# State-space stage: last states copied by ScalarE from two buffers of h, a series of four fitted terms, D * x summed on TensorE

## The diff under test

`h` gets two buffers, and ScalarE instead of VectorE copies its last column, one step later, with a semaphore on which the scan two states on waits. The series has four fitted terms in place of six, so two of its VectorE steps go. D * x enters pY by a matmul of a diagonal matrix `through` with xc at state 0, and `finish` only multiplies pY by z. TensorE's `output` waits on the second of the two `finish` instructions.

```diff
+ATANH = (0.33333208, 0.20010764, 0.14000903, 0.14005993)
-        dB, h = st.sb("dB", [P, KD, TS]), st.sb("h", [P, KD, TS])
+        dB, h = st.sb("dB", [P, KD, TS]), st.sb("h", [P, 2, KD, TS])
+        through = st.sb("through", [P, KD, P])
...
-                def add_state(g, n):
+                def add_state(g, n, par):
                     for k in range(KD):
+                        if n == 0:
+                            pe.matmul(pY[k][:, 0:TS], through[:, k, :], xc[:, par, k, :], start=True, stop=False)
                         pe.wait_ge(state.sem, state_at(g, f"hC{k}"))
-                        pe.matmul(pY[k][:, 0:TS], ident[:, :], hC[:, n % 2, k, :], start=n == 0, stop=n == NSTATE - 1).then_inc(y_made, 1)
+                        pe.matmul(pY[k][:, 0:TS], ident[:, :], hC[:, n % 2, k, :], start=False, stop=n == NSTATE - 1).then_inc(y_made, 1)
                 def output(i):
-                    pe.wait_ge(fin.sem, fin.after(i, "y"))
+                    pe.wait_ge(fin.sem, fin.after(i, "y1"))
...
-                        do(cv[:, :, :], e1[:, :, :], ACT.Copy, scale=1.0 / 13)
+                        do(cv[:, :, :], e1[:, :, :], ACT.Copy, scale=ATANH[3])
...
+                def keep_last(g, n):
+                    act.wait_ge(state.sem, state_at(g, "scan1"))
+                    act.activation(last_h[:, :, n], h[:, n % 2, :, TS - 1], ACT.Copy).then_inc(last_set, 1)
...
                             decay(0, 1 - par)
+                        if n or not first:
+                            keep_last(g - 1, (n - 1) % NSTATE)
...
                     elif at == (13, 0):
-                        series(j, 11, "s13")
+                        series(j, 2, "p3")
                     elif at == (13, 1):
-                        series(j, 9, "s11")
-                    elif at == (13, 2):
-                        series(j, 7, "s9")
+                        series(j, 1, "p2")
                     elif at == (14, 0):
-                        series(j, 5, "s7")
+                        series(j, 0, "p1")
                     elif at == (14, 1):
-                        series(j, 3, "s5")
-                    elif at == (14, 2):
-                        since(j, "s3")
+                        since(j, "p0")
                         do(dve.scalar_tensor_tensor(cv[:, :, :], cv[:, :, :], 1.0, dtx[:, par, :, :], ALU.add, ALU.mult))
...
                     for k in range(KD):
-                        dve.scalar_tensor_tensor(yT[:, k, :], xc[:, par, k, :], dpar[:, k:k + 1], pY[k][:, 0:TS], ALU.mult, ALU.add).then_inc(fin.sem, 1)
-                    dve.wait_ge(fin.sem, fin.after(i, "y1"))
-                    dve.tensor_tensor(yT[:, :, :], yT[:, :, :], z[:, par, :, :], ALU.mult).then_inc(fin.sem, 1)
+                        dve.tensor_tensor(yT[:, k, :], z[:, par, k, :], pY[k][:, 0:TS], ALU.mult).then_inc(fin.sem, 1)
...
                             dve.wait_ge(dA_set, g * KD + (k + 1))
-                            dve.tensor_tensor_scan(h[:, k, :], dA[:, n % 2, k, :], dB[:, k, :], last_h[:, k, n:n + 1], ALU.mult, ALU.add
+                            if not (first and n < 2):
+                                dve.wait_ge(last_set, g - 1)
+                            dve.tensor_tensor_scan(h[:, n % 2, k, :], dA[:, n % 2, k, :], dB[:, k, :], last_h[:, k, n:n + 1], ALU.mult, ALU.add
...
-                            dve.tensor_tensor(hC[:, n % 2, k, :], h[:, k, :], pC[n % 2][:, 0:TS], ALU.mult).then_inc(state.sem, 1)
-                        dve.tensor_copy(last_h[:, :, n], h[:, :, TS - 1]).then_inc(state.sem, 1)
+                            dve.tensor_tensor(hC[:, n % 2, k, :], h[:, n % 2, k, :], pC[n % 2][:, 0:TS], ALU.mult).then_inc(state.sem, 1)
...
+                for k in range(KD):
+                    dve.tensor_scalar(through[:, k, :], ident[:, :], dpar[:, k:k + 1], None, ALU.mult).then_inc(setup, 1)
```

More of the change, by code:

```diff
@@ L1174, in mamba @@
     NT, SUB, BC = NP // TS, TS // TR, 2 * NSTATE
-    setups = 11
+    setups = 13
     with Stage(nc, "mamba") as st:
@@ L1203, in mamba @@
                                 "y_made", "o_made", "o_set", "o_kept", "out_free"))
-        prep = Steps(st.sem("prep"), "c00 c01 c10 c11 c20 c21 c30 c31 tail xc z rest1 rest2 s s11 s9 s7 s5 s3 ln dt dtx")
+        prep = Steps(st.sem("prep"), "c00 c01 c10 c11 c20 c21 c30 c31 tail xc z rest1 rest2 s p2 p1 p0 ln dt dtx")
         acts = Steps(st.sem("acts"), "sT0 sT1 pre0 pre1 z0 z1 x_sig z_sig hi rank mid mid2 lo "
-                                     "dt_abs0 dt_abs1 dt_relu0 dt_relu1 u u_ln u_inv square s13")
-        state = Steps(st.sem("state"), "scan0 scan1 hC0 hC1 last dB0 dB1")
-        fin = Steps(st.sem("fin"), "y0 y1 y")
+                                     "dt_abs0 dt_abs1 dt_relu0 dt_relu1 u u_ln u_inv square p3")
+        state = Steps(st.sem("state"), "scan0 scan1 hC0 hC1 dB0 dB1")
+        fin = Steps(st.sem("fin"), "y0 y1")
+        last_set = st.sem("last_set")
         scatter = Scatter(st, e_dst, e_dst.weight, by_dst)
@@ L1347, in chunk @@
                             prepare(i + 1, 1 - par, n)
-                        add_state(g, n)
+                        add_state(g, n, par)
                 pe.wait_ge(wts, 16 * 9)
@@ L1476, in tap, with series @@
                             do(dve.scalar_tensor_tensor(cv[:, k, :], pre[:, k, t:t + TS], cw[:, k, t:t + 1], cv[:, k, :], ALU.mult, ALU.add))
-                def series(j, odd, before):
-                    since(j, before) if before != "s13" else scalar_has(j, "s13")
-                    do(dve.scalar_tensor_tensor(cv[:, :, :], cv[:, :, :], 1.0 / odd, e1[:, :, :], ALU.add, ALU.mult))
+                def series(j, i, before):
+                    since(j, before) if before != "p3" else scalar_has(j, "p3")
+                    do(dve.scalar_tensor_tensor(cv[:, :, :], cv[:, :, :], ATANH[i], e1[:, :, :], ALU.add, ALU.mult))
                 def prepare(j, par, slot, place):
```

## What the kernel has to compute

```python
def _mamba(xs, ...):                       # xs: nodes x 256, in an order of the nodes
    xc, z = jnp.split(xs @ in_proj_w.T, 2, axis=-1)
    xc = jax.nn.silu(conv4(xc) + conv_b)
    dbc = xc @ x_proj_w.T
    dt = jax.nn.softplus(dbc[:, :16] @ dt_proj_w.T + dt_proj_b)
    Bm, Cm = dbc[:, 16:32], dbc[:, 32:]
    dA = jnp.exp(dt[:, :, None] * -jnp.exp(A_log))
    dBx = (dt * xc)[:, :, None] * Bm[:, None, :]
    # h = dA_t * h + dBx_t ;  y_t = h @ C_t   over all nodes, 16 states per feature
    y = scan(dA, dBx, Cm) + xc * D_param
    return (y * jax.nn.silu(z)) @ out_proj_w.T
```

## Where the time went without the edit

| what | value |
|---|---|
| time, median of 3 | 8769.81 us (8768.77 to 8776.59) |
| profiled execution, its own time / span in the records | 8779.48 us / 8777.8 us |
| the stage in the span: first ScalarE instruction, last ScalarE instruction, first load of the next stage | 2234.86, 3581.44, 3586.90 us |
| busy from 3100 to 3300 us of 200: VectorE / GpSimd / TensorE / ScalarE | 188.13 / 161.16 / 137.57 / 90.14 us |
| VectorE scans, 448 in all | 490.9 us busy |
| GpSimd's 782 scatter DMAs in the stage | 1022.3 us busy |

### One profiled run, no edit

The page is one execution under the profiler, slowest core; times in us unless marked ns, Lnnn a source line. Parts: engine busy times, 40 slices in busy tenths (PEclk is TensorE's granted clock), DMA queues, the critical chain, the costliest instruction groups (busy, mean ns, idle before and its releaser), DMA issues. The chain is left out here.

```text
span 8777.8 us, 111367 instructions
## 1 busy us (share of the span) xinstructions
PE 5217.7 (59%) x16913; PEld 3418.7 (39%) x16914; DVE 5857.5 (67%) x11845; ACT 3431.2 (39%) x10745; POOL 5893.3 (67%) x5946
## 2 busy tenths in 40 slices
PE   0033155656576776577775656666667777677775
PEld 0021044445232333344443444444445444445443
DVE  9989644445699999766666864444446666655556
ACT  0001033333444444588883210000048888533333
POOL 4777777776788888577772117777427777377775
PEclk9999977777777777777777878778877777777777
DMA  1021133333100000344551003333225555354444
GB/s 31 1 20 39 50 105 105 105 105 111 41 10 10 14 10 8 92 133 132 132 132 51 25 29 105 105 105 105 75 80 133 133 133 133 93 134 131 130 130 118
DMA packets 383968, 731.14 MB, mean 83 GB/s; under 512 B 137089, under 2 KB 205074, under 8 KB 383186
## 3 DMA queue, kind: packets, MB, share of 16 engines
q0 software_dynamic: 254432, 564.71, 24.1%
q1 hardware_dynamic: 129394, 164.96, 6.7%
HBM read 672.47 MB, written 56.81 MB: 83 GB/s over the span
## 5 line engine op out<-in xcount | busy, mean ns | idle before, releaser
L730 POOL DMA_INDIRECT pass_g<-tab,pass_stage x3328 | 3167.6, 952 | 1190.8 <-issue 1009.7
L751 PE MATMUL pass_agg<-pass_msg,pass_oh 128*128 128x260 f32 (+2 forms) x6656 | 2519.5, 545 | 725.9 <-ACT pass_msg L692 521.6
L813 DVE TENSOR_TENSOR acc<-acc,pass_agg 128x260 f32 (+2 forms) x4160 | 1762.8, 424 | 1528.5 <-PE pass_agg L751 1090.4
L751 PEld LDWEIGHTS pass_agg<-pass_msg,pass_oh 128*128 128x128 f32 x6656 | 1711.0, 273 | 1409.4 <-ACT pass_msg L692 483.7
L692 ACT ACTIVATE pass_msg<-pass_g,pass_msg 128x64 f32<-128x64 f32 (+1 forms) x7488 | 1954.0, 351 | 10.1
L161 POOL DMA_INDIRECT by_dst<-mamba_spay,mamba_sidx x782 | 1022.3, 1307 | 255.4 <-issue 228.0
L730 POOL DMA_INDIRECT pass_g<-table,pass_stage x832 | 786.6, 945 | 269.2 <-issue 253.1
L199 POOL DMA_INDIRECT by_src<-place_spay,place_sidx x782 | 750.5, 960 | 309.8 <-issue 237.8
L751 PE MATMUL pass_agg<-pass_g,pass_oh 128*128 128x258 f32 x1664 | 562.2, 510 | 402.0 <-DMA pass_g<-tab,pass_stage 381.8
L739 PE MATMUL pass_ed<-pass_edb,pass_ohT 128*128 x2520 | 340.8, 185 | 772.7 <-issue 679.0
L1274 PE MATMUL mamba_pY<-mamba_hC,ident 128*128 128x448 f32 x896 | 535.2, 733 | 352.4 <-DVE mamba_hC L1564 352.3
(11 more groups left out here) (322 smaller groups left out, 6283.5 us busy)
## 6 DMA issues: line engine op xcount, KB each, us to landing
pass_row<-local_rows SPq DMA_DIRECT2D x318, 256.0 KB, 3.6
pass_g<-tab,pass_stage POOLq DMA_INDIRECT x3328
pass_g<-table,pass_stage POOLq DMA_INDIRECT x832
tab<-acc SPq DMA_DIRECT2D x14, 910.0 KB, 4.3
by_src<-place_spay,place_sidx POOLq DMA_INDIRECT x782
by_dst<-mamba_spay,mamba_sidx POOLq DMA_INDIRECT x782
tab<-acc SPq DMA_DIRECT2D x7, 899.5 KB
place_x_in<-in_x_dram SPq DMA_DIRECT2D x7, 896.0 KB, 5.2
```

The costliest lines, as they stand in the source:

```text
L730: pool.indirect_dma_start(out=g[:, k, j, 0:gw], out_offset=None, in_=table, in_offset=bass.IndirectOffsetOnAxis(ap=stage[:, k, j:j + 1], a ...
L751: pe.matmul(p_agg[j % 4][:, 0:mw], oh[:, k, j, :], msg[:, k % MD, j, 0:mw], start=True, stop=True).then_inc(agg, 1)
L813: dve.tensor_tensor(acc[:, tid, 0:mw], acc[:, tid, 0:mw], p_agg[j % 4][:, 0:mw], ALU.add).then_inc(added, 1)
```

## On the chip

Change in run time: -0.45%.

The changed kernel takes 8733.84 us (median of 5, 8726.95 to 8743.32) against 8776.59 us (median of 5, 8768.77 to 8778.31) before: a ratio of 0.9955, 95% interval 0.9941 to 0.9970, that is 42.8 us less by the medians.

A forecast was written before the change was run, and what follows sets the result against it. VectorE was taken to bound the state-space stage. Boundaries of -2.15 us times 13 (-28 us), -2.2 for the first chunk and -1.2 for the last finish gave about -31 us: 8739 us, range 8728 to 8756.

The forecast's parts named there:

- The series, 2.0 us a chunk: Softplus series on VectorE: two removed steps free 1.00 us each, in slots where VectorE waits for nothing.
- The copies: Last-state copies on VectorE: 16 at 0.07 us between starts give 1.1 us a chunk, of which 0.8 counted.
- The end of a chunk: Chunk boundary: finish shrinks 1.2 us, but added diagonal matmuls take 1.67 us ahead of dB's TensorE wait; loses about 0.45.
- ScalarE's copies lengthen the wait before the softplus product: Chain before the softplus: ScalarE's new copies lengthen it by an estimated 0.2 us per boundary.
- Together: Sum per chunk boundary: -2.0 - 0.8 + 0.45 + 0.2 = -2.15 us, times 13 is -28 us.
- The series of the first chunk: First chunk of the stage: its shorter series gives -2.2 us, once.
- The end, -1.2 us: Last chunk's finish: shrinks to two products, giving -1.2 us, once.
- GpSimd's scatter would cap the gain: Scatter ends some 33 us ahead of the stage's last ScalarE copy; would cap the full 60 us near that.
- The way to slower: Semaphore wait before the scan costs VectorE 0.24 us, 224 times: +54 us, about 8793 us; slower by over 0.2%: chance 0.03.

## Afterwards

### Why the prediction held, and where its steps missed

The main cause is VectorE's freed work in slots where it waits for nothing: two steps of the softplus series and 16 copies of a last state in every chunk. With these two parts and D * x left on VectorE the kernel took 46 us less (8728.8 for 8774.9), as much as with the whole change (8733.8 for 8776.6, 43 us less). Between two finishes VectorE's own time fell from 88.24 to 85.25 us a chunk, while its waits stayed nearly the same, 4.18 and 3.98 us. D * x summed on TensorE alone gave 8780.1 for 8774.4, no gain: 1.25 us a chunk of VectorE's work went and 1.27 us of waiting came.

Of the two parts the series is the larger: alone it took 29 us off the kernel (8745.0 for 8774.4), the copies alone 14 (8760.3). Within the stage their shares do not add: the series alone shortened it by 44 us, the copies alone by 21, both together by 44. So what the copies add to the series is not settled.

The forecast was 8739 us, 31 us less than the 8769.8 us on which it was based; 8733.8 was measured, in the range. That it lies only 5 us off is in part luck: the gain was 43 us and not 31, but the kernel before took 8776.6 us in this comparison, 7 us more than the base. In the changed stage the two profiles differ by 45 us: 39.0 between the first and the last finish, for which the forecast had 28, 2.9 ahead of them (forecast 2.2) and 3.1 behind (forecast 1.2). Step by step:

- The series, 2.0 us a chunk. Right. With the series alone VectorE's own time went from 88.24 to 86.21 us a chunk, and the section from the softplus product to the next finish from 26.43 to 24.44.
- The copies, 0.07 us each by the distance of starts and not their recorded 0.17. Right. A bare round of a state went from 4.28 to 4.21 us. Of 1.1 us a chunk the forecast counted 0.8; VectorE's own time fell by 1.1 with the copies alone and by 1.0 on top of the series. The Trainium skill, "VectorE: DVE Perf Modes", the section on the TRN2 errata, gives a VectorE instruction from SBUF to SBUF 58 cycles and one per element at 0.96 GHz; by that, an estimate, the copy of two elements is (58 + 2) / 0.96 GHz = 0.06 us. The trace agrees: 0.07.
- The end of a chunk loses about 0.45 us, since TensorE holds it. Right in kind, too large: finish shrank by 1.2 us and the wait behind it grew from 2.7 to 4.1 us on average, yet a whole chunk, own time and waits, became only 0.02 us longer by D * x, both without the other two parts (92.42 to 92.44) and with them (89.23 to 89.25).
- ScalarE's copies lengthen the wait before the softplus product by 0.2 us. The cost is there: over all profiles, where the dt matmuls ran at the same level of the clock, the wait was on average 1.60 us with ScalarE's copies and 1.47 without at the lower level, 1.05 and 0.74 at the higher. But the wait as a whole went the other way, from 1.43 to 1.07 us, as the dt matmuls ran at the higher level in 12 of 12 chunks and before in one.
- Nothing was said of TensorE's clock, and this is the term that was missing. The granted clock was 0.75 before and 0.81 after, and a second profile of each kernel gave the same. It has two levels here, 1.2 and 2.4 GHz, and the matmuls of a stage get a mix: four passes into pY take 3.35 us at the one and 1.67 at the other. The Trainium skill, "TensorE: Matmul & The Clock Gate", Part 1, names these two states; the trace agrees with the factor of two. Within one kernel, the one with D * x alone on TensorE, the wait before the softplus product is 1.5 us in chunks with slow dt matmuls and 0.74 in the others. With the series alone, where TensorE's program is unchanged, the clock was 0.79 and the waits fell by themselves by 1.1 us a chunk, on top of the 2.0.
- Together: -3.2 us a chunk measured for -2.15 forecast. Of the 1.0 between them 0.56 lies in the wait before the softplus product, most of it the clock's: with ScalarE's copies and the levels of the kernel before, this wait would be about 1.55 us, an estimate from the waits above, and it was 1.07. Of the rest 0.27 lies at the end of a chunk (finish and the wait behind it came to +0.18 for +0.45), where the clock's share is not isolated, and 0.2 in the copies.
- The series of the first chunk, -2.2 us. Missed: the first scan came 56.4 us after the stage's start, before and after. The steps did go (with the series alone it came after 54.0), but in the changed kernel the opening matmuls found the lower clock: the first projection took 6.30 us for 4.86, the first dt 2.68 for 1.74. The 2.9 us gained ahead of the first finish come from the chunk behind that scan.
- The end, -1.2 us. It was -3.1 us from the last finish to the next stage's load (13.4 to 10.3), since the last output matmuls also ran at a higher clock, 3.71 us for 5.39.
- GpSimd's scatter would cap the gain near 33 us. Missed: its last DMA came 37 us earlier, and the cap moved along. In most plain rounds of a state GpSimd issues three DMAs, and the one that starts during VectorE's scans takes 1.4 us for 0.96, so its pace follows VectorE's round; this is read from the rows, and no run isolates it.
- The way to slower, 0.24 us for each added wait before a scan: it cost nothing, the scan starts 1.06 us after the product before it, as without the wait.

What stays open: what raises the clock. It was higher in every kernel with a shorter round or more matmuls (0.76 to 0.81), but not in order of either. Also open: the series alone shortened its stage by 44 us, yet the kernel by 29. In its profile 12 us came back in later stages with the same code, 8 of them in the next edge pass, where the last sum trailed GpSimd's last gather by 24.2 us for 16.2 to 17.1 in the other kernels.

### What to carry to other kernels

Price a small instruction on the bounding engine by the distance of starts and not by its record, and count freed work only up to the next wait that another engine ends: 1.2 us taken from VectorE ahead of a TensorE wait was worth nothing. When the bounding engine's round gets shorter, TensorE's granted clock can move too (0.75 to 0.79 here, with no edit of TensorE), so look at the waits behind its matmuls before and after: freed work added up here, waits did not. An engine that another one holds up in every round is no fixed cap: GpSimd's end moved by 31 to 37 us with the round.

### What the runs showed of the hardware that was not expected

- TensorE's mean granted clock in one stage came again to 0.01 in a second execution of two kernels (0.75 and 0.75 before, 0.81 and 0.81 after), and it rose from 0.75 to 0.79 by edits of VectorE's and ScalarE's instructions alone.
- GpSimd's 782 scatter DMAs went from 1307 to 1248 ns on average with no edit of GpSimd's program (1293 to 1257 in the second profiles).
- What a scatter DMA on GpSimd takes depends on what VectorE is doing when it starts. In the kernel before, from the first finish on, it was recorded with 0.96 to 0.97 us on average when it started during a product with an operand in PSUM (dB or hC, 266 of them), with 1.67 us during a scan (200) and 1.81 us during a series step (45), whose operands all lie in SBUF.
